# Block products of a graph network: two 256-column matmuls into one PSUM region in place of one of 512 columns

### What is the reference?

```python
h = relu(layernorm(x)); x = x + concat(h, adj @ (h @ nW.T) / deg) @ lW.T       # layer 0
h = relu(layernorm(x)); x = x + relu(top700(adj) @ (tanh(h @ Wp + bp) @ Wg) + bg)  # layer 1
h = relu(layernorm(x)); x = x + relu(adj @ einsum(h) + node @ b)               # layer 2
h = relu(layernorm(x))                                                         # layers 3A, 3B, 3C
h1 = h @ W1 + b1;  n1 = layernorm(relu(A @ h1) + h1, g1, be1)   # A = adj scaled by dinv on both sides
h2 = n1 @ W2 + b2; n2 = layernorm(relu(A @ h2) + n1, g2, be2)
h3 = n2 @ W3 + b3; x = x + layernorm(relu(A @ h3) + n2, g3, be3)
```

### What was edited?

In the last four layers each block now issues a 256-column matmul on the high part of H and another on the low part, with the same weights and into the same 256 columns of PSUM, as layers 0 and 1 do. The copy `CROSS` by ScalarE and the sum by VectorE are gone, and VectorE's next operation reads PSUM directly. In the layers 3A to 3C it writes `SUM2` and signals that PSUM may be used again; it waits there for the previous tile's use of `SUM2`.

```diff
-            def cross(p, k):
-                if p <= LAYER1:
-                    return
-                n = T * p + k.t
-                act.wait_ge(lo_used, PRIME + 2 * (n + 1))
-                act.wait_ge(sum_ready, n)
-                nc.scalar.activation(CROSS[:, :], cross_of(k.s), ACT.Copy).then_inc(cross_ready, 1)
...
-                    if old:
-                        cross(p, k.prev())
...
-                cross(p, LAST)
...
-                if p <= LAYER1:
-                    dve.wait_ge(lo_used, PRIME + 2 * (n + 1))
+                dve.wait_ge(lo_used, PRIME + 2 * (n + 1))
+                if p <= LAYER2:
...
                 else:
-                    dve.wait_ge(cross_ready, past(p, AFTER) + t + 1)
-                    nc.vector.tensor_tensor(SUM[:, :], main_of(k.s), CROSS[:, :], ALU.add).then_inc(sum_ready, 1)
+                    if p == LAYER3C and beyond(t):
+                        dve.wait_ge(out_ready, t)
+                    else:
+                        dve.wait_ge(row_ready, n)
+                    nc.vector.tensor_scalar(SUM2[:, :], main_of(k.s), 0.0, column(DINV, t), ALU.max,
+                                            ALU.mult).then_inc(sum_ready, 1)
                     dve.wait_ge(sum_ready, n + 1)
-                    if p == LAYER2:
-                        nc.vector.scalar_tensor_tensor(out=X[:, t, :], in0=SUM[:, :], scalar=0.0, in1=X[:, t, :],
-                                                       op0=ALU.max, op1=ALU.add).then_inc(y_ready, 1)
-                    else:
-                        nc.vector.tensor_scalar(SUM2[:, :], SUM[:, :], 0.0, column(DINV, t), ALU.max,
-                                                ALU.mult).then_inc(sum2_ready, 1)
-                        dve.wait_ge(sum2_ready, past(p, L3) + t + 1)
-                        nc.vector.tensor_tensor(Y[:, :], SUM2[:, :], R[:, t, :], ALU.add).then_inc(y_ready, 1)
-                    dve.wait_ge(y_ready, past(p, AFTER) + t + 1)
+                    nc.vector.tensor_tensor(Y[:, :], SUM2[:, :], R[:, t, :], ALU.add).then_inc(y_ready, 1)
+                    dve.wait_ge(y_ready, past(p, L3) + t + 1)
...
-                        if p <= LAYER1:
-                            w = F + 2 if p == LAYER0 else F
-                            nc.tensor.matmul(pacc[s][:, 0:w], lhs, H[:, b, 0:w], start=begin, stop=False)
-                            mm = nc.tensor.matmul(pacc[s][:, 0:F], lhs, lo_of(b), start=False,
-                                                  stop=end and j == HB - 1)
-                        else:
-                            both = bass.AP(H, b * HC, [[T * HC, P], [F + ONE, 2], [1, F]])
-                            mm = nc.tensor.matmul(pacc[s][:, :], lhs, both, start=begin, stop=end and j == HB - 1)
+                        w = F + 2 if p == LAYER0 else F
+                        nc.tensor.matmul(pacc[s][:, 0:w], lhs, H[:, b, 0:w], start=begin, stop=False)
+                        mm = nc.tensor.matmul(pacc[s][:, 0:F], lhs, lo_of(b), start=False,
+                                              stop=end and j == HB - 1)
```

More of the change, by code:

```diff
@@ L272, in main_of @@
             return pacc[s][:, 0:F]
-        def cross_of(s):
-            return pacc[s][:, F:2 * F]
         def hi_of(j):
```

### Where does the old version spend its time?

The page is one execution under the profiler, slowest core; times in us unless marked ns, Lnnn a source line. Parts: engine busy times, 40 slices in busy tenths (PEclk is TensorE's granted clock), DMA queues, the critical chain, the costliest instruction groups (busy, mean ns, idle before and its releaser), DMA issues.

```text
span 2339.6 us, 43420 instructions
## 1 busy us (share of the span) xinstructions
PE 2285.4 (98%) x14308; PEld 2019.7 (86%) x14308; DVE 1667.5 (71%) x3245; ACT 869.8 (37%) x1169; POOL 413.0 (18%) x526
## 2 busy tenths in 40 slices
PE   8999998999999999999999999989999999999998
PEld 6999998999988888888888888878888788878887
DVE  6766666888876666666667656677777777778777
ACT  5444444777740000000013444444444443443332
POOL 5001111444310000000000212212222122212222
PEclk9999998999999999999999999999999999999999
DMA  3444442555510000000103444445554455536663
GB/s 134 156 138 139 133 143 78 172 162 163 170 58 10 18 18 10 18 19 10 68 0 102 156 164 161 159 139 166 174 170 151 149 168 164 171 132 207 202 202 123
DMA packets 55565, 285.38 MB, mean 122 GB/s; under 512 B 6432, under 2 KB 13120, under 8 KB 55360
## 3 DMA queue, kind: packets, MB, share of 16 engines
q1 hardware_dynamic: 49088, 278.62, 36.2%
q10 hardware_dynamic: 6400, 5.90, 0.8%
HBM read 281.08 MB, written 3.41 MB: 122 GB/s over the span
## 4 chain that ended last, share of the span: by engine, by line
PE 94%; DVE 3%; issue 1%; ACT 1%; POOL 1%; DMA 1%; ACTq 0%; DVEq 0%; SPq 0%; POOLq 0%
PE bank L1267 31%; PE bank L1299 26%; PE bank L1306 20%; PE bank L1294 7%; PE bank L1295 7%; PE bank L1344 1%; DVE H L955 1%; PE bank L1325 1%; DVE LO L839 1%; PE bank L1505 0%; DMA SHIFT<-in_be 0%; POOL H L455 0%; DMA X<-in_x 0%; POOL VE L466 0%; ACT HI L511 0%
## 5 line engine op out<-in xcount | busy, mean ns | idle before, releaser
L1299 PE MATMUL bank<-H,HI 128*128 128x512 f32 x2704 | 676.0, 399 | 16.0 <-DVE H L955 12.1
L1299 PEld LDWEIGHTS bank<-H,HI 128*128 128x128 f32 x2704 | 497.6, 189 | 124.8 <-issue 15.0
L1306 PE MATMUL bank<-H,LO 128*128 128x256 f32 (+1 forms) x4056 | 547.7, 285 | 0.9 <-DVE LO L839 0.8
L1306 PEld LDWEIGHTS bank<-H,LO 128*128 128x128 f32 x4056 | 516.4, 190 | 15.2 <-DVE LO L839 2.4
L1267 PE MATMUL bank<-EHI,H 128*128 128x512 f32 x1664 | 521.9, 394 | 0.3 <-DVE ELO L1124 0.3
L466 POOL TENSOR_TENSOR VE<-MV,EPSC 128x1 f32 (+1 forms) x156 | 152.3, 977 | 1858.9 <-DVE MV L883 1858.9
L1134 DVE SCALAR_TENSOR_TENSOR ACC<-bank,NODE,ACC 128x256 f32<-128x256 f32 x806 | 352.1, 479 | 180.0 <-PE bank L1267 168.1
L1267 PEld LDWEIGHTS bank<-EHI,H 128*128 128x128 f32 x1664 | 312.7, 188 | 74.6 <-DVE ACC L1134 1.2
L1294 PE MATMUL bank<-H,HI 128*128 128x258 f32 (+1 forms) x1352 | 336.5, 289 | 7.4 <-DVE H L959 2.8
L511 ACT ACTIVATE HI<-RAW 128x1664 fp32r<-128x1664 f32 x156 | 248.5, 1594 | 252.3 <-PE bank L1299 166.9
L1295 PE MATMUL bank<-H,HI 128*128 128x256 f32 x1352 | 329.0, 283 | 0.0
(11 more groups left out here) (155 smaller groups left out, 2379.4 us busy)
## 6 DMA issues: line engine op xcount, KB each, us to landing
RAW<-in_adjb SPq DMA_DIRECT2D x156, 832.0 KB, 4.5
RAWX<-in_adjb SPq DMA_DIRECT2D x52, 832.0 KB, 4.4
RAWY<-in_adjb SPq DMA_DIRECT2D x52, 832.0 KB, 4.5
RAWZ<-in_adjb SPq DMA_DIRECT2D x52, 832.0 KB, 4.4
EW<-in_e_w SPq DMA_DIRECT2D x16, 512.0 KB, 3.6
out<-X ACTq DMA_DIRECT2D x26, 128.0 KB, 1.9
X<-in_x SPq DMA_DIRECT2D x1, 2560.0 KB, 12.0
WONE<-in_w ACTq DMA_DIRECT2D x3, 256.0 KB, 4.7
```

The costliest lines, as they stand in the source:

```text
L1299: mm = nc.tensor.matmul(pacc[s][:, :], lhs, both, start=begin, stop=end and j == HB - 1)
L1306: mm = nc.tensor.matmul(pacc[s][:, 0:w], LO[:, q, j * P:(j + 1) * P], H[:, q * HB + j, 0:w], start=False, stop=False, skip_group_check=True)
```

### What were the times without the change?

| what | value |
|---|---|
| median of 3 runs | 2342.3 us (2341.78 to 2342.38) |
| profiled execution, its own time | 2341.76 us |
| its span in the trace | 2339.6 us |
| TensorE busy (matmuls) | 2285.4 us, 98% |
| VectorE busy | 1667.5 us, 71% |
| ScalarE busy | 869.8 us, 37% |
| 512-column matmuls of the blocks (L1299), 2704 of them | 676.0 us busy |
| TensorE's share of the chain that ended last | 94% |
| TensorE waiting at L1299 for VectorE's cuts of H (L955), last four layers | 12.1 us |
| TensorE waiting at L1344 for VectorE's new row (L912), same stretch | 5.6 us |

### Faster or slower?

The changed kernel took 2347.59 us (median of 14 runs, 2345.45 to 2349.73), the kernel before 2341.83 us (14 runs, 2339.84 to 2342.87). The profiled execution took 2345.45 us, its span is 2343.3 us.

The account below looks back on a forecast made before the run. The prediction took TensorE's unbroken run of matmuls to bound the four changed layers. It summed 2342.3 + 14.5 for the matmul pairs - 2 for the removed copy and sum to about 2355 us, between 2349 and 2364.

Parts of the forecast that it names:

- +14.5: Last four layers: matmul pairs cost 0.07 us more per half tile; 208 halves add about 14.5 us of TensorE work.
- -2: Layer boundaries and kernel end: removing copy and sum there returns some 2 us together.
- an unbroken run of matmuls: Inside the four changed layers: TensorE, busy 98% of the span, is the whole chain, with VectorE and ScalarE beside it.
- what is removed is mostly off the path: Copy and sum run under the next tile's matmuls, exposed only on a layer's last tile; removal returns some 2 us.
- The end itself: Kernel end: copy, sum and hand-overs take 0.87 us; the next operation may grow a little as it reads PSUM.
- The pair's price: Each block in the four layers: two 256-column matmuls take 237 ns against 232, about 5 ns more, 0.07 us a half.
- The rival named in the forecast: Freed VectorE and ScalarE time shortens TensorE's 17.7 us of waits, covering added work: 2342 us; 0.06 within 0.2%, 0.03 faster.

Follow-up runs that it names:

- matmuls alone: Kernel before with each 512-column matmul split into two of 256; copy kept, VectorE taking the larger value instead of the sum: 2350.07 us, ratio 1.0036.
- removal alone: Changed kernel with the 512-column matmul put back, copy and sum still gone, low product left out of the result: 2334.96 us, ratio 0.9971 to the kernel before.
- run 78: Not a follow-up run: words of "run 78 times in each kernel", the count of one VectorE operation, 0.48 us at the median reading PSUM, 0.35 reading SBUF.

### Why the forecast had the direction right and the size wrong

**The main cause.** The change is two effects of opposite sign, and they overlap. Splitting each 512-column matmul in two adds TensorE work: with copy and sum already gone, going from the wide matmul to the pairs raised the time from 2334.96 to 2347.43 us, by 12.5. Taking away ScalarE's copy and VectorE's sum, with the wide matmul kept, lowered it from 2341.29 to 2334.96 us, by 6.3, since in two layers TensorE had been waiting for a chain of work that the sum was part of. The net is the 6.1 us by which the changed kernel is slower on that chip. The forecast had some +14.5 and -2, and so 2355 us against the measured 2347.6.

**What bounds the kernel.** The forecast said that inside a layer the path is an unbroken run of matmuls. That holds in layer 2 and in 3C, where removing copy and sum left the period of a tile, the time from one tile to the next, as it was (10.58 and 9.09 us). It failed in layers 3A and 3B. There a ring of waits (VectorE's bias add, the sum, normalization, LO, then HTLO, the low part of the turned row, TensorE's dense product of that row, and the next bias add) was a little longer than TensorE's own work: tiles took 10.07 and 10.14 us on average, and 10.04 with copy and sum gone. With only the bias add moved out of the ring, and all work kept, tiles took 10.04 and 10.03 us and the kernel 3.4 us less.

**The step that failed: "what is removed is mostly off the path".** This term was -2 us and measured -6.3. By layers of the traces it is -1.4 in 3A, -3.9 in 3B, -1.0 in 3C (its end included) and nothing in layer 2. The times between transposes, one tile's to another's, in us and tiles counted from 0, show where it lies in 3A and 3B:

| stretch | before | after | matmuls alone | copy and sum out alone | bias add moved alone |
|---|---|---|---|---|---|
| 3A, tile 0 to 24 | 242.17 | 243.98 | 243.96 | 241.42 | 241.41 |
| 3B, tile 0 to 1 | 11.70 | 10.66 | 10.65 | 10.51 | 11.63 |
| 3B, tile 1 to 24 | 233.22 | 233.33 | 234.12 | 230.90 | 230.77 |

In the two long stretches copy and sum cost 0.75 and 2.32 us, 3.1 us in all. That is the ring, for moving the bias add alone gains 0.76 and 2.45 there. The end of the kernel gives 0.7 us and the first tiles of 3A, 3B and 3C some 1.3, which is the -2 that the forecast had. The other 1.2 us lie between the first two tiles of 3B. TensorE's timeline at their transposes, in the kernel before and in that with copy and sum out alone:

```profile
1835.63 0.44 PE L1344 MATMUL bank<-IDN,ROW 128*128 128x128 f32 x2 [2.02 <-DVE ROW L912]
...
1847.33 0.38 PE L1344 MATMUL bank<-IDN,ROW 128*128 128x128 f32 x2
```

```profile
1833.09 0.44 PE L1325 MATMUL bank<-IDN,ROW 128*128 128x128 f32 x2 [1.65 <-DVE ROW L894]
...
1843.60 0.38 PE L1325 MATMUL bank<-IDN,ROW 128*128 128x128 f32 x2
```

There, before, TensorE waited 2.02 us for VectorE's new row at the transposes of tile 0, and the granted clock was 0.79 on average over the 8 us around it (1834 to 1842), full speed being 2.4 GHz and the other level 1.2; with copy and sum gone it waited 1.65 us, and the clock was 1.00 (1831 to 1839). But the clock was 1.00 after that wait (1837 to 1845) with only the matmuls split, copy and sum kept, and 0.79 (1833 to 1841) with the bias add moved alone. So these 1.2 us are not shown to hang on copy and sum; each is one trace, and why the clock falls there stays open.

The sizes depend on the order of counting. With the pairs already in, taking out copy and sum gave only 2.6 us (2350.07 to 2347.43), near the forecast's 2; and the pairs with copy and sum kept cost 8.8 us, not 14.5. Either way it is the same step that failed: in 3A and 3B TensorE's matmuls were not the whole path, and the ring's slack, time in which TensorE waited, was put at nothing.

The end itself was sized rightly: from the first operation behind the matmuls to the end of the span it was 7.33 us (2339.6 - 2332.27) and is 6.64 (2343.3 - 2336.66).

**Why it was not seen.** The waits before the dense product are short, and a busy row does not show them. In the stretch from 1860 to 2060 us, in layer 3B, the views by window of the kernel before and of the kernel without copy and sum read (stretch: length, busy us and instructions of PE, PEld, DVE, ACT, POOL, then clock, DMA share, GB/s):

```profile
1860.00:2060.00 200.00, 200.00 (x1179) 175.29 (x1178) 147.27 (x279) 80.55 (x96) 46.31 (x40) 1.00 0.51 168
```

```profile
1860.00:2060.00 200.00, 200.00 (x1195) 176.16 (x1195) 144.09 (x261) 77.09 (x80) 45.93 (x41) 1.00 0.51 170
```

TensorE is busy for all 200 us in both, yet it got through 1179 matmuls in the first and 1195 in the second. The Trainium skill, "Trainium Kernel Development and Optimization", section "Performance Expectations", warns that matmul busy time is a bad metric for how close a kernel is to roofline, because matmuls are pipelined; these rows agree, in that the same 200 us busy stand beside 1179 and 1195 matmuls. What showed the wait is the period: two transposes 20 tiles apart. The forecast compared half a tile at the end of 3A with half a tile of layer 1, and did not set the periods of 3A and 3B side by side, which differ by 0.07 us for the same work.

**The pair's price.** The step was right, its size a little high. It took 0.07 us for each half of a tile, from layer 1. Second halves cost that, 3.08 us on average in layer 3A against 3.01. First halves cost 0.04 there: 3.06 us against 3.02, as this row of the chain of the kernel before has it:

```profile
1783.03 3.02 PE bank L1299 x13
```

So a tile costs 0.11 us more, and 104 tiles 11.4 us. The lengths of the four layers in the traces, with copy and sum gone, give 11.2, and the medians 12.5. Why the first half is cheaper was not tried. The Trainium skill, "TensorE: Matmul & The Clock Gate", section "Back-to-back issue gap", gives for one isolated matmul at 2.4 GHz a fixed 2.5 ns beside its columns, and says that a sustained stream is spaced otherwise; an estimate by that page's isolated figure is 2704 x 2.5 ns = 6.8 us. The rows show more: 0.04 and 0.07 us for 13 extra matmuls are 3 and 5 ns each, and the measurement decides.

**The rival named in the forecast.** It was that freed VectorE and ScalarE time shortens TensorE's waits for cut blocks of H and for new rows enough to cover the added work. Its direction was right and its place was mostly not: the waits for cuts of H barely moved (12.1 to 11.4 us) and those for new rows fell from 5.6 to 3.2, while the dense product no longer came right behind HTLO (0.05 us before, 0.42 after). The list of waits has only 0.2 us for HTLO in the kernel before. A likely reason is that the profile models the ends of matmuls, and that the rest hides in those; this is argued, not shown.

**The two parts do not add.** The matmuls alone cost 8.8 us and the removal alone saved 6.3, which would leave 2.5; together they cost 6.1. By the table, 2.3 of the 3.6 us between them lie in the long stretches, 0.8 in 3A and 1.5 in 3B. This is the ring's slack: the removal alone takes it away, the pairs alone fill all of it in 3A and about two thirds in 3B, and it can be won only once. Another 1.2 us are the short stretch between the first two tiles of 3B, which was long in the kernel before and in neither part alone.

### What carries over to other kernels?

An engine that reads 98% or 100% busy can still be paced by a ring of waits through others: compare the period of a tile between stretches that do the same work, and look at how close the last operand comes before the instruction that needs it. Here it landed only 0.05 us ahead, and every operation on its chain was on the path, though VectorE stood idle for some 2 us of each turn. Two changes that each remove the same slack must be priced together, not one by one.

### What was not expected of the hardware?

The same VectorE operation on 128x256 float32 values, run 78 times in each kernel, took 0.48 us at the median reading PSUM and 0.35 us reading SBUF, so of the 0.42 us that leaving out the sum saves, 0.13 is paid back at once. Two matmuls of 256 columns with the same weights cost 3 to 5 ns more than one of 512, although each loads its weights again and the weight loads are then busy for all 200 us of the stretch in 3B, where they had 175.29.
